# Two last groups of four tiles, own rows inside the loop, and normalization and row copies shared out differently, in a graph layer on one core

## The chip, the core and the metric

The kernel runs on one core of a Trainium2 chip. The core has TensorE (matrix products into PSUM), VectorE, ScalarE and GpSimd (arithmetic on SBUF; the first two also on PSUM), SyncE, which only issues DMAs here, and 16 DMA engines. In profile rows these are PE (PEld for its weight loads), DVE, ACT, POOL and SP; a name with a q, as SPq, is that engine's sequencer issuing a DMA. The engines run their own instruction streams and wait for one another on semaphores. The metric is the device time of one execution in microseconds.

## The reference

3125 nodes with 128 features, 103125 edges sorted by destination, 3 attributes an edge. Cut to what matters:

```python
h   = jnp.maximum(_layernorm(x, axis=-1), 0.0)
m   = jnp.concatenate([h[src], edge_w], axis=1)
t   = jax.nn.leaky_relu(m @ W1.T, negative_slope=0.01)
s   = jax.ops.segment_sum(t, dst, num_segments=n_nodes)
deg = jax.ops.segment_sum(ones, dst, num_segments=n_nodes)
h_N = s / jnp.maximum(deg, 1.0)[:, None]
out = x + jax.nn.relu(jnp.concatenate([h, h_N], axis=1) @ W2.T + b2)
```

## The kernel before, in words

**Head.** Nodes lie in 25 tiles of 128, in five chunks of five. VectorE takes the statistics of a chunk, ScalarE the root, VectorE normalizes tile by tile (L387); TensorE transposes (L640, `turn`), ScalarE applies relu into `h_t` (L312), TensorE projects with the first half of W1 (L655), ScalarE copies the result to `p_sb` (L330) and rounds it to bf16 (L331). SyncE stores `p_sb` to `proj` in DRAM, one store a chunk (L225). The projected rows are also split into three bf16 parts, `p_parts`: GpSimd (chunks 0 to 3) and VectorE (chunk 4) subtract the first part (L189), ScalarE and VectorE make the second and third.

SyncE's queue stands in this order: the loads of `x`, of the source list, of weights, indices and edges; then a wait for `narrowed` (VectorE turns the source list into 16 bits, L403), the store of that list to DRAM, a wait for that store, two loads of it spread over all partitions (`src_all`, L218), and only then the five stores of `proj`.

**Loop.** Edges go in 116 groups of 7 tiles of 128 edges. In each group six tiles are fetched from `proj` by GpSimd, one indirect DMA a tile (L273, "gather"), into `ring`, which has two slots; a slot is free again once TensorE has added it (`z_ready`). The seventh tile is "picked": VectorE makes one-hot matrices of its sources against all 25 node tiles (`hot_t`, L453), and TensorE multiplies them with the three parts (75 products, L678). A group's sum in PSUM is edge attributes (`edge_part`, L668), plus picks, plus gathered rows through an identity in f32 (`add_gathered`, L689). Then ScalarE scales by the slope (`low`, L342), VectorE takes the maximum (`leaky`, L502), and the result is split into three bf16 parts by turns: ScalarE t_high (L349), VectorE subtracts (L507), ScalarE t_middle (L351), VectorE t_low (L511). TensorE multiplies the parts with a one-hot of destinations in a window of 64 nodes (L715) and counts edges (L721), and VectorE adds both to `sums` (L487). Three semaphores order it: `parts_ready` (L511 done), `sums_ready` and `summed`. TensorE's order in a step g is: sum of gathered rows of g, products of group g-1, edge product and picks of g+1.

**Tail.** LATE is group 114, of 7 tiles, LAST is group 115, of one tile. The "own" rows, `h_t` times the first half of W2 (`own_part`, L698, four tiles a step), are made in seven steps placed around these two groups; ScalarE copies them to `u_sb` (L336) and GpSimd adds the bias (L285). The counts of LATE and LAST are added first (L492), TensorE transposes the 25 degrees (L778), VectorE inverts them (L611), and after the message sums of both groups TensorE multiplies `sums` with the second half of W2 (L790); ScalarE scales by the inverse degree (L377), VectorE and GpSimd add, clamp and add `x` (L630, L624, L291, L293), and the rows are stored.

Nothing but program order and semaphores sets the order of work; every engine's program is written out by hand.

## Time and profile before

| | us |
|---|---|
| median of the runs | 948.11 |
| runs | 947.67 to 948.62 |
| the profiled execution | 945.05 |
| its span, first to last instruction | 943.2 |
| busy PE / DVE / ACT / POOL | 837.5 / 783.6 / 345.5 / 691.3 |
| mean granted clock of TensorE | 0.981 |

TensorE's busy time is counted with pipelined matmuls, whose modelled ends overlap, so 89% busy does not say that it is at its limit. The POOL row counts only the gathers' own time; between two of them lie about 0.30 us that the profile calls "issue".

### The profile page before, as it was taken

The numbers are of one execution on the slowest core, as the hardware profiler recorded it, in microseconds if no ns is written. First come the engines' busy times: TensorE is split into PE (matmuls) and PEld (weight loads), VectorE is DVE, ScalarE is ACT, GpSimd is POOL, SyncE is SP. The second block draws the span as 40 slices with busy tenths as digits, with TensorE's granted clock in tenths as the row PEclk, the third lists the DMA queues.
The fourth block names the chain that finished last, engine by engine and source line by source line (L and its number), as shares of the span: only waits on it lengthen the run. The fifth ranks groups of instructions, "written<-read, shape, count | busy, mean of one in ns | idle before, by whom it ended". The sixth has DMA issues, their size and how long they took to land.

```text
span 943.2 us, 30743 instructions
## 1 busy us (share of the span) xinstructions
PE 837.5 (89%) x12742; PEld 717.7 (76%) x12742; DVE 783.6 (83%) x1151; ACT 345.5 (37%) x407; POOL 691.3 (73%) x717
## 2 busy tenths in 40 slices
PE   4689899899999899999899899999899999999975
PEld 3578777788787777788787787788787788788764
DVE  7888888788888888888888888888888888888844
ACT  3533333333333333333333333333333333333333
POOL 3877777777777777777777777777777777777743
PEclk9889999999999999999999999999999999999987
DMA  6422222222222222222222222222222222222202
GB/s 162 115 61 71 66 68 66 67 68 68 70 69 68 66 68 67 68 67 69 67 69 67 68 68 68 65 69 71 66 68 68 66 68 69 67 70 69 62 21 69
DMA packets 66417, 65.97 MB, mean 70 GB/s; under 512 B 29996, under 2 KB 54690, under 8 KB 66244
## 3 DMA queue, kind: packets, MB, share of 16 engines
q0 software_dynamic: 22112, 45.33, 17.4%
q1 hardware_dynamic: 43436, 17.90, 7.4%
q8 instruction: 129, 2.11, 0.9%
q10 hardware_dynamic: 696, 0.26, 0.1%
q14 instruction: 44, 0.36, 0.1%
HBM read 60.17 MB, written 3.27 MB: 67 GB/s over the span
## 4 chain that ended last, share of the span: by engine, by line
POOL 69%; issue 23%; DVE 3%; PE 2%; ACT 1%; DMA 1%; SPq 0%; DVEq 0%; POOLq 0%
POOL ring L273 68%; PE ps L698 1%; DVE norm L387 1%; DMA last_i<-src_last 1%; DVE ps L507 1%; ACT t_middle L351 0%; PE ps L790 0%; DVE u_sb L630 0%; PE ps L689 0%; SPq L201 0%; POOL norm L189 0%; DVE stats L393 0%; DMA ring<-proj,src_sb 0%; DVE ps L502 0%; ACT t_high L349 0%
## 5 line engine op out<-in xcount | busy, mean ns | idle before, releaser
L273 POOL DMA_INDIRECT ring<-proj,src_sb x691 | 662.4, 959 | 210.5 <-issue 210.5
L678 PEld LDWEIGHTS ps<-p_parts,hot_t 128*128 128x128 bf16 x8625 | 493.1, 98 | 23.8 <-issue 0.9
L678 PE MATMUL ps<-p_parts,hot_t 128*128 128x128 bf16 x8625 | 502.2, 219 | 0.0
L689 PE MATMUL ps<-ring,ident 128*128 128x512 f32 x462 | 181.6, 516 | 67.2 <-DMA ring<-proj,src_sb 66.9
L453 DVE TENSOR_TENSOR hot_t<-ps,node_of 128x3200 bf16<-128x3200 int16 x114 | 207.9, 1824 | 3.9
L342 ACT ACTIVATE low_sb<-ps 128x896 f32<-128x896 f32 x116 | 105.8, 912 | 282.5 <-PE ps L689 282.5
L511 DVE TENSOR_TENSOR t_low<-ps,t_middle 128x896 bf16<-128x896 f32 x116 | 125.9, 1085 | 83.6 <-ACT t_middle L351 83.6
L689 PEld LDWEIGHTS ps<-ring,ident 128*128 128x128 f32 x462 | 79.1, 191 | 141.7 <-DMA ring<-proj,src_sb 80.8
L502 DVE TENSOR_TENSOR ps<-ps,low_sb 128x896 f32<-128x896 f32 x116 | 126.5, 1091 | 47.9 <-ACT low_sb L342 30.2
L349 ACT CAST t_high<-ps 128x896 bf16<-128x896 f32 x116 | 104.4, 900 | 146.1 <-DVE ps L502 144.9
L351 ACT CAST t_middle<-ps 128x896 bf16<-128x896 f32 x116 | 104.4, 900 | 134.7 <-DVE ps L507 134.7
L507 DVE TENSOR_TENSOR ps<-ps,t_high 128x896 f32<-128x896 f32 x116 | 126.7, 1092 | 2.2 <-ACT t_high L349 2.2
L715 PE MATMUL ps<-hot,t_high 128*128 128x64 bf16 x806 | 83.7, 194 | 3.0 <-DVE t_low L511 3.0
L715 PE MATMUL ps<-hot,t_low 128*128 128x64 bf16 x806 | 83.8, 194 | 0.0
L715 PE MATMUL ps<-hot,t_middle 128*128 128x64 bf16 x806 | 83.8, 194 | 0.0
L715 PEld LDWEIGHTS ps<-hot,t_middle 128*128 128x128 bf16 x806 | 72.2, 99 | 12.7 <-issue 0.3
L715 PEld LDWEIGHTS ps<-hot,t_high 128*128 128x128 bf16 x806 | 73.5, 99 | 8.5 <-issue 4.1
L481 DVE TENSOR_TENSOR hot<-dst_n,columns 128x448 bf16<-128x448 int16 x116 | 72.8, 628 | 1.5 <-issue 1.1
L715 PEld LDWEIGHTS ps<-hot,t_low 128*128 128x128 bf16 x806 | 72.4, 99 | 0.0
L668 PE MATMUL ps<-w_split,e_split 126*128 126x512 bf16 x231 | 65.7, 365 | 5.9 <-DVE e_split L421 5.0
L721 PE MATMUL ps<-hot,ones_b 128*128 128x64 bf16 x806 | 42.6, 194 | 0.0
L421 DVE SCALAR_TENSOR_TENSOR e_rest<-e_raw,signs 126x128 f32<-126x128 bf16 x116 | 40.8, 352 | 0.0
(59 smaller groups left out, 305.9 us busy)
## 6 DMA issues: line engine op xcount, KB each, us to landing
ring<-proj,src_sb POOLq DMA_INDIRECT x691
e_raw<-edge_rows SPq DMA_DIRECT2D x116, 63.0 KB
src_all<-src_narrow SPq DMA_DIRECT2D x115, 32.0 KB
proj<-p_sb SPq DMA_DIRECT2D x5, 320.0 KB, 3.4
out<-norm SPq DMA_DIRECT2D x6, 256.0 KB
x_sb<-x SPq DMA_DIRECT2D x4, 320.0 KB, 4.5
w_raw<-w1b_rows SPq DMA_DIRECT2D x1, 441.0 KB
src_sb<-src_cols SPq DMA_DIRECT2D x1, 413.0 KB, 8.3
```

Of the source, the lines that this page charges most:

```text
L273: nc.gpsimd.indirect_dma_start(ring[:, s, t, :], None, proj, bass.IndirectOffsetOnAxis(ap=src_sb[:, g * TPG + t:g * TPG + t + 1], axis=0)) ...
L342: nc.scalar.mul(low_sb[:, s, 0:tiles * F], z_ps[s][:, 0:tiles * F], SLOPE).then_inc(low_done, 1)
L349: nc.scalar.copy(t_high[:, s, 0:tiles].rearrange("p t f -> p (t f)"), whole).then_inc(high_done, 1)
L351: nc.scalar.copy(t_middle[:, s, 0:tiles].rearrange("p t f -> p (t f)"), whole).then_inc(middle_done, 1)
L453: nc.vector.tensor_tensor(hot_t[:, g % HOTS], source.unsqueeze(1).to_broadcast([P, TILES, P]), node_of[:, :, :], ALU.is_equal).then_inc(ho ...
L481: return nc.vector.tensor_tensor(dst, dst_n[:, ds(g * TPG, TPG)].unsqueeze(2).to_broadcast([P, TPG, WIN]), columns[:, ds(at, WIN)].unsquee ...
L502: nc.vector.tensor_tensor(whole, whole, low_sb[:, s, 0:tiles * F], ALU.max).then_inc(t_ready, 1)
L507: nc.vector.tensor_tensor(whole, whole, t_high[:, s, 0:tiles].rearrange("p t f -> p (t f)"), ALU.subtract).then_inc(rest_ready, 1)
L511: nc.vector.tensor_tensor(t_low[:, s, 0:tiles].rearrange("p t f -> p (t f)"), z_ps[s][:, 0:tiles * F], t_middle[:, s, 0:tiles].rearrange(" ...
L678: last = nc.tensor.matmul(z_ps[s][:, DMA_TILES * F:TPG * F], hot_t[:, g % HOTS, c, :], p_parts[:, c, part, :], start=False, stop=False)
L689: last = nc.tensor.matmul(z_ps[s][:, lo:hi], ident[:, :], rows[:, lo:hi], start=False, stop=True)
L715: last = nc.tensor.matmul(dst[:, 0:WIN], part, one_hots[:, t, :], start=(t == 0 and n == 0), stop=(t == tiles - 1 and n == 2))
```

## The change

- Groups 0 to 113 stay as they are. The last 8 tiles are split into LATE and LAST of four tiles each, both gathered, none picked (before: seven and one). There are 692 gathers in place of 691 and 114 picked tiles in place of 115.
- For those two groups VectorE makes the parts alone (`end_parts`): maximum into SBUF, then two subtractions whose second operand is the upper half of the f32 number read as bf16. ScalarE only scales.
- Own rows are made one tile at a time in steps 2 to 26 of the loop. The bias is a second product, a row of ones with the bias row. GpSimd's bias additions are gone.
- In the head VectorE normalizes three tiles of a chunk and ScalarE two (`Identity` with scale and shift; VectorE makes the shift). VectorE copies the projected rows of chunks 2, 3 and 4 to `p_sb`; ScalarE rounds to bf16 from `p_sb`. The source list is narrowed in chunk 3 rather than 1. GpSimd begins its subtractions after VectorE's last normalization.
- The picked sources have four slots and are loaded up to three groups ahead. The source list is laid out in 57 rows of 256 rather than 116 of 128.

The diff, cut to its core:

```diff
-LAST_TILES = -(-(EDGES - (GROUPS - 1) * GROUP) // P)
+END_TILES = -(-EDGES // P) - (GROUPS - 2) * TPG
+LATE_TILES = -(-END_TILES // 2)
+LAST_TILES = END_TILES - LATE_TILES
+BY_ACT = 2
+KEPT_BY_DVE = 3
+AHEAD = 3
+SOURCE_SLOTS = 4
+OWN_FROM = 2
...
 SyncE
-            load_sources(0, 0)
-            load_sources(1, 1)
+            for g in range(AHEAD):
+                load_sources(g)
             for c in range(CHUNKS):
-                sp.wait_ge(proj_sb, c + 1)
+                sp.wait_ge(proj_sb[c], 1)
...
 GpSimd
+            pool.wait_ge(norm_done, CHUNKS * (TPC - BY_ACT))
...
-            for n in range(OUT_STEPS):
-                lo, hi = out_tiles(n)
-                pool.wait_ge(u_done, n + 1)
-                nc.gpsimd.tensor_tensor(u_sb[:, lo:hi, :], u_sb[:, lo:hi, :],
-                                        b2_all[:, :].unsqueeze(1).to_broadcast([P, hi - lo, F]), ALU.add).then_inc(u_biased, 1)
...
 ScalarE
+            def normalize(c):
+                act.wait_ge(shift_done, c + 1)
+                for t in range((c + 1) * TPC - BY_ACT, (c + 1) * TPC):
+                    nc.scalar.activation(norm[:, t, :], x_sb[:, t, :], ACT.Identity, bias=shift[:, t:t + 1],
+                                         scale=rstd[:, t:t + 1]).then_inc(norm_by_act, 1)
...
+            def keep_own(t):
+                act.wait_ge(u_ps, t + 1)
+                nc.scalar.copy(u_sb[:, t, :], own_ps).then_inc(u_done, 1)
...
             for g in range(1, LATE):
                 low(g, g % 2)
                 upper_parts(g, g % 2)
-            for n in range(U_BEFORE):
-                keep_u(n)
-            low(LATE, LATE % 2)
-            upper_parts(LATE, LATE % 2)
-            for n in range(U_BEFORE, U_STEPS):
-                keep_u(n)
-            low(LAST, LAST % 2, LAST_TILES)
-            upper_parts(LAST, LAST % 2, LAST_TILES)
+                if own_tile(g - 1) is not None:
+                    keep_own(own_tile(g - 1))
+            low(LATE, LATE % 2, LATE_TILES)
+            low(LAST, LAST % 2, LAST_TILES)
...
 VectorE
+            def keep_rows(c):
+                tiles = slice(c * TPC, (c + 1) * TPC)
+                dve.wait_ge(proj_ps, c + 1)
+                nc.vector.tensor_copy(p_sb[:, tiles, :], wide[2 + c % 2].rearrange("p (t f) -> p t f", f=F)).then_inc(proj_sb[c], 1)
...
+            def end_parts(n, g, s, tiles):
+                whole, rest = (a[:, n, 0:tiles].rearrange("p t f -> p (t f)") for a in (ends_t, ends_rest))
+                least = t_low[:, s, 0:tiles].rearrange("p t f -> p (t f)")
+                dve.wait_ge(low_done, g + 1)
+                if n == 0:
+                    dve.wait_ge(picked, PICKS)
+                nc.vector.tensor_tensor(whole, z_ps[s][:, 0:tiles * F], low_sb[:, s, 0:tiles * F], ALU.max).then_inc(t_ready, 1)
+                dve.wait_ge(t_ready, g + 1)
+                nc.vector.tensor_tensor(rest, whole, upper(whole), ALU.subtract).then_inc(rest_ready, 1)
+                dve.wait_ge(rest_ready, g + 1)
+                nc.vector.tensor_tensor(least, rest, upper(rest), ALU.subtract).then_inc(parts_ready, 1)
...
+            add_counts(0, LATE)
+            end_parts(0, LATE, LATE % 2, LATE_TILES)
+            add_counts(1, LAST)
             dve.sem_inc(all_counted, 1)
+            end_parts(1, LAST, LAST % 2, LAST_TILES)
...
 TensorE
+            def own_part(t):
+                if t > 0:
+                    pe.wait_ge(u_done, t)
+                nc.tensor.matmul(own_ps, h_t[:, t * P:(t + 1) * P], w2a_sb[:, :], start=True, stop=False)
+                nc.tensor.matmul(own_ps, ones_row[:, :], b2_row[:, :], start=False, stop=True).then_inc(u_ps, 1)
...
                 group(g - 1, 1 - s)
-                edge_part(g + 1, 1 - s)
-                pick(g + 1, 1 - s)
+                if g + 1 < LATE:
+                    edge_part(g + 1, 1 - s)
+                    pick(g + 1, 1 - s)
+                else:
+                    edge_part(LATE, 1 - s, LATE_TILES)
+                if own_tile(g) is not None:
+                    own_part(own_tile(g))
             edge_part(LAST, LAST % 2, LAST_TILES)
...
+            counts(0, LATE, LATE_TILES)
+            add_gathered(LATE, LATE % 2)
+            counts(1, LAST, LAST_TILES)
+            add_gathered(LAST, LAST % 2)
```

**In the order of instructions.** SyncE's queue in the head, from the source list's store on; before (`src_narrow` is the list in DRAM):

```order
L214 DMA src_narrow<-last_n 116x128
L218 DMA src_all<-src_narrow 128x128 x2
L225 DMA proj<-p_sb 128x5x128 x5
L218 DMA src_all<-src_narrow 128x128
L229 DMA e_raw<-edge_rows 126x128
```

and in the changed kernel:

```order
L247 DMA src_narrow<-last_n 57x256
L254 DMA src_all<-src_narrow 128x128 x3
L262 DMA proj<-p_sb 128x5x128 x5
L266 DMA e_raw<-edge_rows 126x128
L254 DMA src_all<-src_narrow 128x128
```

The third load of sources has moved ahead of the stores.

TensorE between the picks of a group and the sum of the next in the loop, before, and then in the changed kernel in a step with an own tile:

```order
L678 MATMUL ps<-p_parts,hot_t 128x128 [waits hott_ready]
L678 MATMUL ps<-p_parts,hot_t 128x128 x74
L689 MATMUL ps<-ring,ident 128x512 [waits gathered0]
L689 MATMUL ps<-ring,ident 128x256
```

```order
L732 MATMUL ps<-p_parts,hot_t 128x128 [waits hott_ready]
L732 MATMUL ps<-p_parts,hot_t 128x128 x74
L750 MATMUL ps<-w2a_sb,h_t 128x128 [waits u_done]
L751 MATMUL ps<-b_row,ones_row 128x128
L743 MATMUL ps<-ring,ident 128x512 [waits gathered0]
L743 MATMUL ps<-ring,ident 128x256
```

The own tile, with its wait for ScalarE's copy of the one before, stands ahead of the next sum.

VectorE in the tail (`counted`, `counts_ready`: the counts of a group), from the second group's counts on; the branches and the instructions for a wider window are left out. Before, and then in the changed kernel from the first group's parts on:

```order
L492 ISA [waits counted,counts_ready]
L492 TENSOR_TENSOR sums<-sums,ps 128x64
...
L502 TENSOR_TENSOR ps<-ps,low_sb 128x896 [waits low_done]
L507 TENSOR_TENSOR ps<-ps,t_high 128x896 [waits high_done]
L511 TENSOR_TENSOR t_low<-ps,t_middle 128x896 [waits middle_done]
L502 TENSOR_TENSOR ps<-ps,low_sb 128x128 [waits low_done]
L507 TENSOR_TENSOR ps<-ps,t_high 128x128 [waits high_done]
L511 TENSOR_TENSOR t_low<-ps,t_middle 128x128 [waits middle_done]
L609 TENSOR_SCALAR degree<-ps 128x25 [waits degree_ps]
```

```order
L560 TENSOR_TENSOR hot_t<-ps,low_sb 128x512 [waits picked,low_done]
L562 TENSOR_TENSOR hot_t<-hot_t 128x512 [waits t_ready]
L564 TENSOR_TENSOR t_low<-hot_t 128x512 [waits rest_ready]
L534 ISA [waits counted,counts_ready]
L534 TENSOR_TENSOR sums<-sums,ps 128x64
...
L560 TENSOR_TENSOR hot_t<-ps,low_sb 128x512 [waits low_done]
L562 TENSOR_TENSOR hot_t<-hot_t 128x512 [waits t_ready]
L564 TENSOR_TENSOR t_low<-hot_t 128x512 [waits rest_ready]
L660 TENSOR_SCALAR degree<-ps 128x25 [waits degree_ps]
```

The first group's parts have moved ahead of the second group's counts, and no part waits for ScalarE but through `low_done`. The buffers named `hot_t` there are those of the picks, used again.

## Rows read from the trace of the kernel before

**Rows 1.** The page: the chain's shares by engine, then the costliest group of instructions.
```profile
POOL 69%; issue 23%; DVE 3%; PE 2%; ACT 1%; DMA 1%; SPq 0%; DVEq 0%; POOLq 0%
...
L273 POOL DMA_INDIRECT ring<-proj,src_sb x691 | 662.4, 959 | 210.5 <-issue 210.5
```

**Rows 2.** The timeline of POOL: start us, us, what; first gather, 684th, last.
```profile
30.68 1.75 POOL L273 DMA_INDIRECT ring<-proj,src_sb  x1 [0.18 <-issue]
...
893.69 0.94 POOL L273 DMA_INDIRECT ring<-proj,src_sb  x1 [0.30 <-issue]
...
902.43 0.95 POOL L273 DMA_INDIRECT ring<-proj,src_sb  x1 [0.30 <-issue]
```

**Rows 3.** The timeline of the head: VectorE, SyncE's queue, ScalarE, GpSimd.
```profile
10.48 0.23 DVE L403 TENSOR_SCALAR last_n<-last_i 116x128 int16<-116x128 int32 x1 [1.27 <-DMA last_i<-src_last]
...
21.72 0.83 SPq L218 DMA_DIRECT2D src_all<-src_narrow  x2
22.59 4.83 SPq L225 DMA_DIRECT2D proj<-p_sb  x5
...
26.34 0.69 ACT L330 COPY p_sb<-ps 128x640 f32<-128x640 f32 x1 [0.29 <-PE ps L655]
...
24.43 6.07 POOL L189 TENSOR_TENSOR norm<-p_sb,p_parts 128x640 f32<-128x640 f32 x2 [3.34 <-ACT p_parts L331]
```

**Rows 4.** Line L225, the stores of the projected rows.
```profile
L225 SPq DMA_DIRECT2D proj<-p_sb x5: 360/428/597, 22.6 to 27.1; - x5
...
DMA to landing us min/median/max: 2.7/3.4/4.2
```

**Rows 5.** Windows of the head: busy by engine, PEclk, DMA share, GB/s.
```profile
19.00:20.00 1.00, 0.64 (x3) 0.42 (x3) 1.00 (x4) 0.52 (x1) 0.45 (x2) 1.00 0.24 86
...
28.00:29.00 1.00, 0.00 (x0) 0.00 (x0) 1.00 (x1) 1.00 (x3) 1.00 (x2) 1.00 1.05 311
```

**Rows 6.** The timeline of two groups near the end: TensorE, then ScalarE.
```profile
881.39 1.56 PE L689 MATMUL ps<-ring,ident 128*128 128x512 f32 x4 [0.32 <-DMA ring<-proj,src_sb]
...
884.00 4.35 PE L678 MATMUL ps<-p_parts,hot_t 128*128 128x128 bf16 x75
...
888.66 1.56 PE L689 MATMUL ps<-ring,ident 128*128 128x512 f32 x4 [0.31 <-DMA ring<-proj,src_sb]
...
894.41 0.91 ACT L351 CAST t_middle<-ps 128x896 bf16<-128x896 f32 x1 [1.17 <-DVE ps L507]
```

**Rows 7.** The chain of waits in order of time: start us, us, what.
```profile
878.52 2.83 DMA ring<-proj,src_sb
...
906.14 0.61 PE ps L715 x21
```

**Rows 8.** The timeline of the tail: VectorE, TensorE, ScalarE.
```profile
902.87 1.09 DVE L511 TENSOR_TENSOR t_low<-ps,t_middle 128x896 bf16<-128x896 f32 x1 [0.97 <-ACT t_middle L351]
...
910.66 0.22 DVE L492 TENSOR_TENSOR sums<-sums,ps 128x64 f32 x1 [0.43 <-DVE sums L492]
...
924.13 0.29 DVE L511 TENSOR_TENSOR t_low<-ps,t_middle 128x128 bf16<-128x128 f32 x1 [0.33 <-ACT t_middle L351]
...
928.96 0.69 DVE L630 TENSOR_TENSOR u_sb<-ps,u_sb 128x512 f32<-128x512 f32 x1 [3.38 <-ACT ps L377]
...
908.02 1.55 PE L689 MATMUL ps<-ring,ident 128*128 128x512 f32 x4
...
920.30 1.80 PE L778 MATMUL ps<-ident,sums 1*128 1x1 f32 x25
...
925.64 8.30 PE L790 MATMUL ps<-w2b_sb,sums 128*128 128x128 f32 x50 [0.82 <-DVE sums L492]
...
906.17 0.58 ACT L336 COPY u_sb<-ps 128x512 f32<-128x512 f32 x1 [0.31 <-PE ps L698]
```

**Rows 9.** Windows of the loop and the tail, for the granted clock.
```profile
180.00:190.00 10.00, 10.00 (x133) 7.86 (x132) 6.38 (x10) 3.11 (x4) 7.56 (x9) 0.84 0.24 65
...
914.00:916.00 2.00, 0.00 (x0) 0.00 (x0) 1.03 (x2) 1.29 (x3) 0.00 (x0) 0.50 0.00 0
```

275 lines of the change are left out of this document (143 added, 132 removed).

## The prediction

> **What bounds the kernel now.** I read the chain of waits first: 69% of it is GpSimd's gather line L273 and 23% is issue time [rows 1]. The group of that line says the same from the other side: 691 gathers are busy 662.4 us, and the 210.5 us of idle time before them is all "issue", so GpSimd never once waited for a ring buffer [rows 1]. The gathers start at 30.68 and the last one starts at 902.43 [rows 2], which is 871.75 / 690 = 1.263 us from start to start, and 6 x 1.263 = 7.58 us for a group. So the run is three pieces: 30.7 us ahead of the first gather, a gather-paced loop that this change leaves at six gathers a group, and what follows the last full group. Only the two ends can give much, and the loop can only lose.
>
> **The ends do not wait for what one would think.** In the head, the first gather needs all five stores of the projected rows. SyncE reaches them only at 22.59, behind two loads of sources that wait for the narrow source list; that list was written to the queue at about 10.7 and the first load of it goes out at 21.72 [rows 3], when the index loads queued ahead of it have drained (86 GB/s and a share of 0.24 at 19 to 20 us) [rows 5]. The last store is issued at 27.1 and lands in no less than 2.7 us [rows 4], so at 29.8; at 28 to 29 us the DMA engines are saturated (share 1.05, 311 GB/s) [rows 5]. Five stores are 5 x 128 x 2560 B = 1.64 MB, 5.2 us at that rate, just about the stretch in which they move. GpSimd's own subtractions of two chunks run from 24.43 to 30.50 [rows 3], and the first gather follows at 30.68. So two things end within 0.7 us of each other: the store stream at 29.8, GpSimd's work at 30.5.
>
> In the tail the last gather starts at 902.43 [rows 2] and lands some 2.8 us later, as one at 878.52 did [rows 7], but TensorE adds LAST's rows only behind the degree transposes of 920.30 to 922.10 [rows 8]. The order of work after group 113 sets the end, not the gathers.
>
> **The head, step by step.** ScalarE takes ten of 25 normalizations, VectorE's 1.27 us wait for the source list [rows 3] moves to a place where the list is there, and VectorE copies chunks 2 to 4 while ScalarE is busy. I take the last chunk to be in SBUF about 2 us before the 27.03 of now [rows 3]. That helps only if the stores wait for it. They don't: the list is written later (VectorE narrows it in chunk 3, some 4 us later by its new place), but still behind the index loads, so SyncE is free at about 21.7 as before; then it issues three source loads in place of two, at 0.83 / 2 = 0.42 us each [rows 3]. The stream starts 0.4 later and carries the same 1.64 MB: it ends at 30.1 or so, and no sooner. GpSimd's subtractions, which now wait for VectorE's last normalization, end well before that. First gather: 30.1 plus the 0.18 between the subtraction's end and the gather, 30.3 against 30.68. **Gain 0.4 us**, between -0.8 (list lands later, stream with gaps) and +1.2 (stream starts at once).
>
> The Trainium skill, "DMA: Bandwidth & Descriptors", section "Why a DMA increments its semaphore by 16 and not by 1", says that a queue of SyncE spreads a copy over the largest number up to 16 that divides the slowest dimension of both sides. By it the destination rows (116 partitions) sit on 4 engines, and the narrow list goes from 4 engines (116 rows) to 3 (57 rows). The thin 86 GB/s fits that; it says the list would stay behind the same slow engines, which speaks for 21.7. By the page's roughly 2 us for a small DMA, were nothing ahead of it, the list would be back by 17, and the head would gain some 4 us more; the 11 us of now [rows 3] speak against that.
>
> **The loop.** There is one gather more (692) and one pick less. Group g = 2 to 26 gets an own tile: two f32 products on TensorE and a 128x128 copy on ScalarE. TensorE's own work in a group is 6.96 us (from its sum of gathered rows at 881.39 to the end of the picks, 884.00 + 4.35) [rows 6]. An f32 product of 128 columns costs 0.26 us (a sixth of the 1.55 us that the sum of 768 columns takes [rows 8]), two of them 0.5; 7.46 is under 7.58. The new wait matters more: an own tile waits until ScalarE has copied the tile before, which stands after t_middle of the same group. From the sum's start at 888.66 to the end of t_middle is 894.41 + 0.91 - 888.66 = 6.66 us [rows 6]; with a copy of 0.27 (somewhat under half of the 0.58 for 512 columns [rows 8]), 0.1 for two signals and 0.5 of products the cycle is 7.5 us. Behind the waiting TensorE stand the next sum, and behind that ScalarE and VectorE. That is 0.05 to 0.1 us under the gathers' pace. GpSimd asks for a buffer only 8.8 us after the last gather of the group that used it, of which landing (2.83 [rows 7]) and summing (1.56) take 4.4, so some 4 us of lag can build up unseen; I count 3, since the run's start has less. **Cost 0**, up to 3 us if a cycle is 7.75. A stretch at a lower clock (0.84 granted at 180 to 190 us [rows 9]) costs TensorE some microseconds and cost GpSimd nothing there.
>
> **The tail.** The last gather of group 113 starts at 893.69 [rows 2], and its parts are ready at 902.87 + 1.09 = 903.96 [rows 8], in both kernels. From there the changed kernel does, with no own tiles and no GpSimd additions between:
> - the edge product of LAST and 28 products of group 113: 1.0 us at full clock (0.61 for 21 of them [rows 7]), 2.2 at half. TensorE idles from about 899 to 904 where it now picks, and now its clock is at half (0.50) after such a rest [rows 9]; I take half: 906.2.
> - four counts and LATE's sum of 512 columns: two thirds of 1.55 [rows 8] is 1.04, 2.1 at half: 908.4. LATE's gathers have landed long before.
> - ScalarE scales 128x512: 0.58, then 909.0 [rows 8].
> - VectorE makes LATE's three parts without ScalarE: three operations on 128x512 at 0.69 [rows 8] with two waits on itself: 2.1, so 911.2. Its one-hot of LAST is done before that.
> - LAST's counts: 0.22 and the branches, 0.75 in all as between 910.66 and 911.4 [rows 8]: 911.9.
> - three parts of LAST: 2.1, so 914.0. Its sum on TensorE (908.7 to 910.8 at half) and scaling are done by 911.4. The 25 transposes take 1.8 [rows 8] after 911.8, then LATE's products: about 914.1, just hidden.
> - from the last t_low's end to the first final product is now 925.64 - 924.42 = 1.22 [rows 8]; with twelve products for three I add 0.1: 915.3.
>
> Against 925.64 that is **10.3 us**. At full clock all through it would be 2 us more; with slips of half a microsecond at four places, 2 less. The final stage (943.2 - 925.64 = 17.56 us) is the same work. Its 25 tiles take TensorE 8.30 us [rows 8], 6.5 at 0.26 each, so a TensorE at full clock could give up to 1.8. I take 0.
>
> The Trainium skill, "TensorE: Matmul & The Clock Gate", section "Part 1: The HAM clock gate", says the array falls back to 1.2 GHz from 2.4 when it rests; the trace agrees with 0.50 [rows 9]. It speaks against moving work out of the tail, since what is left runs cold.
>
> **Sum.** Span 943.2 - 0.4 - 10.3 = 932.5. The profiled execution took 945.05, 1.85 more than its span, and lies 3.06 below the median of the timed runs, 948.11. I take the saving, 10.7, from the median: **937.4 us** (-1.1%).
>
> **Rivals.**
> A. The head gains for real: the list comes back early or the stream is denser than now, and the earlier rows count; 3 us more, 934.4. Against it: share 1.05 during the stores. Chance 0.08.
> B. The tail is bound by LAST's gathers alone: start 902.43 + 1.26, landed 2.8 later at 906.5, then 1.0 + 0.6 + 2.1 + 1.3: 911.5, 3.8 us more saved, 933.6. This needs TensorE and VectorE to have LATE done by then, which their order hardly allows. 0.08.
> C. The loop pays a little: a cycle of 7.7 to 7.9 us in the 25 own groups, less 3 us of cover: 1 to 5 us lost, 938.5 to 942.5. 0.10.
> D. Slower than before: TensorE rests for ScalarE's copy in every own group, its clock falls, and picks run at half. A group then takes some 4 us longer (its 4.35 us of picks twice over, less the 0.1 it has in hand). The saving of 10.7 and the cover of 3 are used up at 13.7 / 4, so from 4 groups at half clock on; at 5 of 25 the time is 948.1 - 10.7 - 3 + 20 = 954.4. For it: one such stretch at 180 to 190 [rows 9]. Against it: TensorE waited for gathers in most groups of now at full clock, and the new rests are no longer. 0.06.
>
> **Chances and range.** Forecast 0.68, whose own range is 935 to 940; A 0.08, B 0.08, C 0.10, D 0.06. The range 933.5 to 941.0 takes in A, most of C, and half of B; what is left out is about 0.15. A measurement tells 0.2% (1.9 us) from no change. Faster 0.91, same 0.04 (the bad end of C), slower 0.05.
>
> **What would show it.** First gather within 0.5 us of 30.3, with the fifth store landing last before it; no GpSimd idle time other than issue; TensorE's cycle 7.4 to 7.6 us in groups 2 to 26; 21 to 22 us from the start of group 113's last gather to the first final product (now 31.95); the three VectorE operations at 0.6 to 0.7 each. It is wrong if GpSimd waits for z_ready in the loop, if the stores start before 22, or if LATE's sum waits for a gather.

## The result, and the profile after

The changed kernel takes 943.15 us (median of 4 timed runs, 942.33 to 943.56) beside 948.37 us (947.67 to 949.55) for the kernel before: ratio 0.9943, 95% interval 0.9925 to 0.996. It is faster by 0.57% (5.2 us), where 1.1% (10.7 us) was forecast; 943.15 lies above the 941.0 at which my range ended. Measured again beside other kernels it came out at 0.9933 (0.9915 to 0.995).

The page of the changed kernel, the chain's shares by engine and the group of the gathers, answering to [rows 1]:

```profile
POOL 70%; issue 23%; DVE 2%; PE 2%; ACT 1%; DMA 1%; ACTq 0%; DVEq 0%; POOLq 0%
...
L307 POOL DMA_INDIRECT ring<-proj,src_sb x692 | 670.7, 969 | 215.2 <-issue 210.6
```

The chain looks as before, GpSimd and issue. But the mean gather takes 969 ns and not 959 (662.4 / 691): the one added gather accounts for 1.0 us of the 8.3 us of added busy time; the rest is gathers that take longer, 2.3 us of it the first one alone. The timeline of POOL shows where, in the head and at the end:

```profile
30.62 4.01 POOL L307 DMA_INDIRECT ring<-proj,src_sb  x1 [4.59 <-DMA proj<-p_sb]
...
41.18 0.94 POOL L307 DMA_INDIRECT ring<-proj,src_sb  x1 [0.30 <-issue]
...
900.50 0.94 POOL L307 DMA_INDIRECT ring<-proj,src_sb  x1 [0.31 <-issue]
```

The first gather starts where it did, but takes 4.01 us (1.75 before, [rows 2]); the last one of group 113, at 893.69 before [rows 2], starts at 900.50. The tail, VectorE and then TensorE, answering to [rows 8]:

```profile
910.88 1.09 DVE L551 TENSOR_TENSOR t_low<-ps,t_middle 128x896 bf16<-128x896 f32 x1 [0.97 <-ACT t_middle L383]
...
918.04 0.69 DVE L560 TENSOR_TENSOR hot_t<-ps,low_sb 128x512 f32<-128x512 f32 x1 [2.18 <-ACT low_sb L375]
...
919.49 0.69 DVE L564 TENSOR_TENSOR t_low<-hot_t 128x512 bf16<-128x512 f32 x1
...
922.41 0.69 DVE L564 TENSOR_TENSOR t_low<-hot_t 128x512 bf16<-128x512 f32 x1
...
904.20 1.56 PE L743 MATMUL ps<-ring,ident 128*128 128x512 f32 x4 [0.57 <-DMA ring<-proj,src_sb]
...
912.03 0.61 PE L720 MATMUL ps<-w_split,e_split 126*128 126x512 bf16 x1 [5.23 <-DVE t_low L551]
...
915.29 2.08 PE L743 MATMUL ps<-ring,ident 128*128 128x512 f32 x2
...
920.93 2.82 PE L835 MATMUL ps<-ident,sums 1*128 1x1 f32 x25 [1.48 <-DVEq L656]
...
925.56 6.61 PE L846 MATMUL ps<-w2b_sb,sums 128*128 128x128 f32 x50 [0.42 <-DVE sums L534]
```

The balance of the two profiled executions, in us:

| piece | before | after | gained | forecast |
|---|---|---|---|---|
| to the first gather | 30.68 | 30.62 | 0.06 | 0.4 |
| to group 113's last gather | 863.01 | 869.88 | -6.87 | 0 |
| to the first final product | 31.95 | 25.06 | 6.89 | 10.3 |
| final stage | 17.56 | 16.14 | 1.42 | 0 |
| span | 943.2 | 941.7 | 1.50 | 10.7 |

The profiled execution of before is 3.3 us below its own median and that of after 0.4 above (943.56), so a difference of 1.5 between the profiles stands for 5.2 between the medians. The forecast column has a loop cost of 0 and the 10.7 of the sum.

The 1.42 us of the final stage are not the change's. The products there took 8.30 us with the clock at 0.50 for the first four us and more, and 6.61 with the clock at 1.00 after two (granted clock of the stage 0.69 and 0.82). Over all traces of the experiments below the stage takes either 16.3 to 16.8 or about 17.6 us, in versions of both kernels: 16.74 for the changed kernel run again, about 17.6 for six of its versions (own60, spread4, k128, inter, top, peak), 16.76 for a version of the kernel before (pad1).

### The profile page after: what moved, and what is told of

It is laid out like the page before. It is cut to its first block, busy times and chain, and to the rows that moved or that the text cites. A ratio compares the mean times of both kernels' runs of the same rounds, so it can differ in the third digit from the quotient of the medians.

```text
span 941.7 us, 30687 instructions
## 1 busy us (share of the span) xinstructions
PE 848.6 (90%) x12714; PEld 722.7 (77%) x12714; DVE 778.8 (83%) x1147; ACT 345.8 (37%) x428; POOL 689.1 (73%) x712
## 4 chain that ended last, share of the span: by engine, by line
POOL 70%; issue 23%; DVE 2%; PE 2%; ACT 1%; DMA 1%; ACTq 0%; DVEq 0%; POOLq 0%
POOL ring L307 70%; ACT ps L409 0%; DMA ring<-proj,src_sb 0%; DMA x_sb<-x 0%; PE ps L743 0%; DVE norm L675 0%; PE ps L707 0%; PE ps L835 0%; DMA proj<-p_sb 0%; PE ps L769 0%; DVE p_sb L443 0%; DVE u_sb L680 0%; DVE stats L427 0%; PE ps L846 0%; DVE w_rest L450 0%
## 5 line engine op out<-in xcount | busy, mean ns | idle before, releaser
L307 POOL DMA_INDIRECT ring<-proj,src_sb x692 | 670.7, 969 | 215.2 <-issue 210.6
L743 PE MATMUL ps<-ring,ident 128*128 128x512 f32 x460 | 184.4, 524 | 57.3 <-DMA ring<-proj,src_sb 56.9
L375 ACT ACTIVATE low_sb<-ps 128x896 f32<-128x896 f32 (+1 forms) x116 | 105.8, 912 | 289.6 <-PE ps L743 289.6
L547 DVE TENSOR_TENSOR ps<-ps,t_high 128x896 f32<-128x896 f32 x114 | 125.3, 1099 | 1.0 <-ACT t_high L381 1.0
L523 DVE TENSOR_TENSOR hot<-dst_n,columns 128x448 bf16<-128x448 int16 x116 | 71.7, 618 | 1.9 <-issue 1.7
L460 DVE SCALAR_TENSOR_TENSOR e_rest<-e_raw,signs 126x128 f32<-126x128 bf16 x116 | 41.3, 356 | 0.0
```

Of the source, the lines that this page charges most:

```text
L307: nc.gpsimd.indirect_dma_start(ring[:, s, t, :], None, proj, bass.IndirectOffsetOnAxis(ap=src_sb[:, g * TPG + t:g * TPG + t + 1], axis=0)) ...
L375: nc.scalar.mul(low_sb[:, s, 0:tiles * F], z_ps[s][:, 0:tiles * F], SLOPE).then_inc(low_done, 1)
L523: return nc.vector.tensor_tensor(dst, dst_n[:, ds(g * TPG, TPG)].unsqueeze(2).to_broadcast([P, TPG, WIN]), columns[:, ds(at, WIN)].unsquee ...
L547: nc.vector.tensor_tensor(z_ps[s], z_ps[s], t_high[:, s].rearrange("p t f -> p (t f)"), ALU.subtract).then_inc(rest_ready, 1)
L743: last = nc.tensor.matmul(z_ps[s][:, lo:hi], ident[:, :], rows[:, lo:hi], start=False, stop=True)
```

## Where the loop lost time: TensorE's step and the gathers

In the 25 groups with an own tile, but for the first few, TensorE's rows repeat every 7.71 us. Its timeline in one of them, with ScalarE's two rows ahead of the pair:

```profile
134.96 0.91 ACT L383 CAST t_middle<-ps 128x896 bf16<-128x896 f32 x1 [1.17 <-DVE ps L547]
135.76 0.27 ACT L387 COPY u_sb<-ps 128x128 f32<-128x128 f32 x1
...
131.82 4.35 PE L732 MATMUL ps<-p_parts,hot_t 128*128 128x128 bf16 x75
136.08 0.49 PE L750 MATMUL ps<-w2a_sb,h_t 128*128 128x128 f32 x2
136.50 0.48 PE L751 MATMUL ps<-b_row,ones_row 1*128 1x128 f32 x2
136.91 1.56 PE L743 MATMUL ps<-ring,ident 128*128 128x512 f32 x4
```

From one sum (129.20, which is 136.91 less 7.71) to the end of t_middle at 135.87 are 6.67 us, as the prediction had it (6.66). The copy ends only 0.16 later, the pair follows 0.05 after it, but takes 0.83 from start to start and not 0.5. Six unstretched gathers take 7.49. The steps are longer, and yet GpSimd waits for nothing but issue:

```profile
132.33 0.95 POOL L307 DMA_INDIRECT ring<-proj,src_sb  x1 [0.30 <-issue]
133.58 1.07 POOL L307 DMA_INDIRECT ring<-proj,src_sb  x1 [0.30 <-issue]
134.96 1.03 POOL L307 DMA_INDIRECT ring<-proj,src_sb  x1 [0.30 <-issue]
...
133.22 0.62 DVE L523 TENSOR_TENSOR hot<-dst_n,columns 128x448 bf16<-128x448 int16 x1
133.82 1.10 DVE L547 TENSOR_TENSOR ps<-ps,t_high 128x896 f32<-128x896 f32 x1
134.83 0.34 DVE L460 SCALAR_TENSOR_TENSOR e_split<-e_rest,signs 126x128 f32<-126x128 bf16 x1
```

Two gathers of the six take 1.07 and 1.03 us. They are the ones that start while VectorE runs the compare L523 (0.26 us of it are left) and the split L460 (0.21 left), both with two inputs in SBUF. The gather at 132.33, in which the compare begins only at 133.22, takes 0.95. 0.13 + 0.09 are the 0.22 us by which the step exceeds 7.49.

The whole timeline of the changed kernel says the same. Of the 8th to the 684th gather 114 take 0.98 us or more, and 113 of them start while a compare or a split has more than 0.15 us to run (130 start so). Of 141 in which such an operation begins only later, one is stretched; of 388 that start inside an operation with one input in PSUM, such as L547, none is. In the kernel before 79 start so and 66 gathers are stretched.

The distance from ScalarE's multiply by the slope in group g to the first gather of group g + 2, which is 4.67 us in some half of the groups of before, stays at 2.78 in the own groups from group 4 on, without any wait. So the "cover" was not there as I had counted it. Theory S, as I wrote it into the expectations: a gather is stretched while VectorE runs an operation with both inputs in SBUF. By the counts above "while" is too wide: it is the start of the gather that must fall into the operation. Theory P: TensorE's step of 7.71 sets the phase at which that happens, and so the gathers' pace.

The Trainium skill, "SBUF — State Buffer", section "SBUF: two separate sides", says that VectorE and GpSimd share one pair of ports, and that a VectorE operation with two SBUF inputs holds it for the whole instruction against a GpSimd operation that reads SBUF. A gather reads its indices (`src_sb`) from SBUF. The rows agree in who stretches whom, and in the length in part: the gather at 133.58 had 0.26 us of the compare before it and lost 0.13. Whether it is the reading of the indices that waits, no run here shows.

## The experiments

All ratios are to the kernel before, run on the same chip in turn. The experiments ran in four batches on four chips, in which the kernel before took 946.28 (spread4 to headold), 949.46 (pad, warm, best, hotps), 947.71 (pad1, k128, inter, top) and 949.82 us (bhot, peak, again); so compare ratios, not medians, across batches. The column "7th" is the start of the 7th gather; "own" is the time from it to the 163rd, "rest" from there to the 684th (the last of group 113), and "tail" from that to the first final product, each from the profiled execution.

| kernel | median us | ratio (95%) | 7th | own | rest | tail |
|---|---|---|---|---|---|---|
| before | 948.37 | 1 | 39.46 | 198.36 | 655.87 | 31.95 |
| after | 943.15 | 0.9943 (0.9925-0.996) | 41.18 | 200.29 | 659.03 | 25.06 |
| again | 942.78 | 0.9933 (0.9915-0.995) | 41.23 | 199.74 | 659.18 | 24.31 |
| spread4 | 940.58 | 0.9932 (0.9908-0.9957) | 41.26 | 197.51 | 657.78 | 24.61 |
| own60 | 941.67 | 0.9945 (0.9928-0.9961) | 41.00 | 197.41 | 660.36 | 24.20 |
| nobias | 938.73 | 0.9918 (0.9888-0.9948) | 41.26 | 197.24 | 657.42 | 23.70 |
| headold | 943.42 | 0.9966 (0.9952-0.9981) | 42.51 | 200.33 | 657.79 | 24.30 |
| pad | 948.63 | 0.9998 (0.9985-1.0011) | 39.30 | 198.87 | 659.16 | 31.75 |
| pad1 | 951.93 | 1.0055 (1.0035-1.0075) | 38.65 | 197.65 | 658.73 | 34.31 |
| k128 | 940.42 | 0.9929 (0.9912-0.9945) | 41.23 | 197.39 | 657.04 | 23.84 |
| warm | 942.27 | 0.9921 (0.9907-0.9934) | 41.23 | 199.75 | 659.00 | 23.72 |
| best | 941.24 | 0.9904 (0.9887-0.9921) | 40.88 | 197.11 | 657.76 | 23.81 |
| hotps | 935.41 | 0.9848 (0.9834-0.9861) | 41.21 | 197.32 | 654.33 | 24.05 |
| bhot | 939.65 | 0.9900 (0.9884-0.9915) | 39.51 | 195.44 | 652.47 | 32.09 |
| inter | 941.48 | 0.9939 (0.9922-0.9956) | 38.51 | 200.12 | 659.05 | 24.47 |
| top | 934.18 | 0.9860 (0.9838-0.9881) | 41.29 | 196.00 | 655.60 | 23.42 |
| peak | 932.10 | 0.9813 (0.9795-0.9831) | 38.52 | 198.25 | 654.57 | 22.97 |

**Where the own tiles stand, and the bias product.** spread4 puts them into every fourth step, own60 into groups 60 to 84, nobias leaves the second product out, and with it b2 from the result.

```diff
-            return g - OWN_FROM if 0 <= g - OWN_FROM < TILES else None
+            return (g - OWN_FROM) // 4 if g >= OWN_FROM and (g - OWN_FROM) % 4 == 0 and g < OWN_FROM + 4 * TILES else None
...
-OWN_FROM = 2
+OWN_FROM = 60
...
-                nc.tensor.matmul(own_ps, ones_row[:, :], b2_row[:, :], start=False, stop=True).then_inc(u_ps, 1)
```

> The changed kernel, with an own tile in every fourth step (2, 6, 10 ... 98) instead of in 25 steps in a row. Theory P (pace): in a row of own steps TensorE needs 7.71 us a step, the gathers fall into that pace because VectorE's operations stretch them, and the 25 steps cost about 25 x 0.2 = 4 to 5 us; with three free steps after each own step nothing adds up, so the kernel is 3 to 5 us faster than the changed one (938 to 940), and gathers of 1.03 to 1.08 us no longer come in every group between 55 and 240 us. Rival N (own steps are free, the longer loop is chance or comes from the head): 943 as the changed kernel.

> The changed kernel, with the same 25 own tiles in steps 60 to 84 instead of 2 to 26. Theory P: same time as the changed kernel within 1 us (943), with TensorE's step at 7.71 us and the first two gathers of each group stretched between groups 60 and 84, and not in groups 4 to 26. Rival N: the stretched gathers stay where they were, at 60 to 240 us, as they come from what the head leaves behind.

> The changed kernel without the second product of an own tile, the row of ones with the bias row: b2 is left out of the result. Theory P: TensorE's step in the own groups falls from 7.71 to 6.88 + 0.42 = 7.30 us, below the gathers' 7.49, so they keep their own pace: 3 to 5 us faster than the changed kernel. A rival W, in which the wait for ScalarE's copy sets the step (its end is 6.88 us after the sum's start): 6.88 + 0.42 too, the same; what tells P from W is whether TensorE waits for u_done in the rows. Rival N: no difference.

Twenty-five own steps in a row cost 2.3 to 3.0 us of "own" (200.29, and 199.74 in again, against 197.24 to 197.51); in own60 "rest" is the longest of all, 660.36, the step in its own groups is again 7.71 and the distance stands still at 4.15. Spread out, or with one product in place of two, the cost in "own" is gone. In the timed runs it isn't shown: I expected 3 to 5 us from spread4 and from nobias, their ratios give 1.0 and 2.4, and the intervals overlap with the changed kernel's. The profiles' pieces and the repetition in "again" carry the reading.

**The head.** headold takes four edits of the head back: the shares of normalization and of row copies, the place of the narrowing, and GpSimd's wait. The third source load stays ahead of the stores.

```diff
-BY_ACT = 2
-KEPT_BY_DVE = 3
+BY_ACT = 0
+KEPT_BY_DVE = 0
...
-            pool.wait_ge(norm_done, CHUNKS * (TPC - BY_ACT))
```

> The changed kernel with the head of before: VectorE normalizes all five tiles of a chunk, ScalarE copies all rows, the source list is narrowed in chunk 1, GpSimd does not wait for the last normalization. Theory H: the new head lets VectorE's operations with two SBUF inputs run one behind the other over the first gather, which takes 4.0 us for 1.75; the old head gives back 1.5 to 2 us, with the first gather at 30.5 to 31 and the seventh 1.7 us earlier than in the changed kernel (941 to 942). Rival: the new head is worth 1 us or more after all, and the kernel gets slower (944 or more).

The rival came, not theory H: the head's edits are worth some 0.2 to 0.3% (0.9966 against 0.9943 and 0.9933; its interval overlaps with the first of them only): without them the first gather starts at 31.75 and the 7th at 42.51. The long gather is there too, as the second one, by the timeline of POOL in headold:

```profile
31.75 1.47 POOL L306 DMA_INDIRECT ring<-proj,src_sb  x1 [2.19 <-DMA proj<-p_sb]
33.52 3.69 POOL L306 DMA_INDIRECT ring<-proj,src_sb  x1 [0.30 <-issue]
```

So the long gather comes without these edits too. inter moves one operation of VectorE out from behind the third parts of the projected rows (L482, four in a row from 30.57 to 33.59 in the changed kernel).

```diff
+            one_hot_sources(1)
             for c in range(1, CHUNKS):
                 third_part(c)
-            one_hot_sources(1)
```

> The changed kernel with VectorE's second one-hot compare of sources (one input in PSUM, 1.82 us) moved from behind the last four of its third parts to in front of them, so that the row of operations with two SBUF inputs no longer covers the first gather. Theory S: the first gather takes 1.0 to 2.5 us instead of 4.0, the 7th starts at 39.5 to 40.5 (now 41.18), unless the four third parts then stretch the second gather by the same 2 to 3 us; if no picks of group 0 come late, time 0 to 1.7 us under the changed kernel's. Rival (the first gather is long for another reason, as the landing of its indices): 4.0 us as before.

The timeline of POOL in inter:

```profile
30.47 1.26 POOL L307 DMA_INDIRECT ring<-proj,src_sb  x1 [4.40 <-DMA proj<-p_sb]
32.03 0.96 POOL L307 DMA_INDIRECT ring<-proj,src_sb  x1 [0.30 <-issue]
33.29 0.94 POOL L307 DMA_INDIRECT ring<-proj,src_sb  x1 [0.30 <-issue]
34.54 1.16 POOL L307 DMA_INDIRECT ring<-proj,src_sb  x1 [0.31 <-issue]
```

The row of third parts on VectorE, in the changed kernel and then in inter:

```profile
30.57 3.02 DVE L482 TENSOR_TENSOR p_parts<-norm,p_parts 128x640 bf16<-128x640 f32 x4
```

```profile
32.59 3.03 DVE L482 TENSOR_TENSOR p_parts<-norm,p_parts 128x640 bf16<-128x640 f32 x4
```

The first gather takes 1.26 us and the 7th comes at 38.51, 2.7 us earlier and sooner than I expected (39.5 to 40.5). So the place of the row made the 4.01. But the same row now lies over the gathers at 33.29 and 34.54 and costs them 0.22 us together, which theory S as I had it does not explain. The long gathers started 0.05 us (changed kernel) and 0.16 us (headold, row at 33.36) behind the row's start. Why the whole row held those, and not the two that started further inside it, stays open. The profile keeps the 2.7 us to the last full group (897.68 against 900.50), but the medians hardly differ (0.9939), so in the timed runs this gain isn't shown for inter alone.

**The price of a pair on TensorE.** pad adds two equal float32 products with 128 rows of weights to every step of the kernel before from group 2 on, pad1 the pair with the single-row bias product. The edit of pad1:

```diff
+                if g >= 2:
+                    nc.tensor.matmul(ps[:, 6, 0:F], h_t[:, 0:P], w2a_sb[:, :], start=True, stop=False)
+                    nc.tensor.matmul(ps[:, 6, 0:F], b2_all[0:1, :], b2_all[0:1, :], start=False, stop=True)
```

> The kernel before, in which TensorE makes two extra float32 128x128 products in every step of the loop from group 2 on (their sums are not used, so the result is the reference's). Theory P (two such products cost TensorE 0.83 us and its step becomes 7.7 us, which the gathers, stretched by VectorE's operations, follow without waiting): steps of 7.7 us in all 110 groups, the loop from the 7th to the 684th gather 15 to 20 us longer than before's 854.2, GpSimd's idle time in front of the gathers still only issue, time 962 to 970 us. Theory C of the prediction (a cover of 3 to 4 us takes the step's excess first, and after that GpSimd waits for TensorE's semaphore z_ready): about 12 to 16 us longer, with some 0.2 us a group of idle time in front of the gathers put down to PE.

> The kernel before with the pair as the changed kernel has it, in every step of the loop from group 2 on: a float32 product with 128 rows of weights and one with a single row of weights (1*128), accumulated in one place of PSUM, not used. It differs from the run with two independent 128-row products, where the pair took 0.50 us from start to start and the loop stayed as before's. Theory K (the single-row product is what costs: its weights are loaded only once the product ahead has ended, and so are those of the product behind it): pair 0.83 us, step 7.70 us in all 110 groups, GpSimd waiting for nothing but issue or up to 0.3 us a group for PE, loop 15 to 25 us longer, time 964 to 974. Rival W (the wait for ScalarE's u_done ahead of the pair, which this kernel does not have, is what costs): pair about 0.50, time as before's.

TensorE's timelines, of pad and then of pad1:

```profile
407.61 0.66 PE L762 MATMUL ps<-w2a_sb,h_t 128*128 128x128 f32 x4
408.11 1.46 PE L689 MATMUL ps<-ring,ident 128*128 128x512 f32 x4
```

```profile
414.28 0.44 PE L762 MATMUL ps<-w2a_sb,h_t 128*128 128x128 f32 x2
414.65 0.48 PE L763 MATMUL ps<-b_all 1*128 1x128 f32 x2
415.07 1.56 PE L689 MATMUL ps<-ring,ident 128*128 128x512 f32 x4
```

My numbers missed in both: I expected 962 to 970 and 964 to 974 us, and the ratio shows no change for pad and 0.55% for pad1. In pad the pair takes 0.50 from start to start, just the prediction's price, and at that price it is free in 112 groups. In pad1 it takes 0.79; the step is 7.58 in nearly all groups (without the wait for the copy that the changed kernel has) and one gather a group takes 1.03. "own" and "rest" show little loss there (856.4 us together, 854.2 in before); the distance falls to 1.65, and 2.4 us of TensorE's lag come out in the tail (34.31 against 31.95). The profiled execution of pad1 is 4.1 us below its median, so its pieces understate what the pair cost.

k128 gives the bias product 128 rows of weights.

```diff
-        b2_row = sb("b2_row", [1, F])
-        ones_row = sb("ones_row", [1, P])
+        b2_row = sb("b2_row", [P, F])
+        ones_row = sb("ones_row", [P, P])
...
-            act.dma_start(b2_row[:, :], b2).then_inc(b2_in, 16)
+            act.dma_start(b2_row[0:1, :], b2).then_inc(b2_in, 16)
```

> The changed kernel with the bias product made of 128 rows of weights (a matrix of ones by a 128x128 matrix whose first row is b2 and whose others are zero) instead of one row; the result is the reference's. Theory K: the pair takes 0.50 to 0.65 us, TensorE's step in own-row groups falls from 7.71 under 7.55, the distance from a group's first gather to the multiply by the slope two groups before goes back to 3.5-4.7 us as before, loop from the 7th to the 163rd gather 197 to 198.5 (now 200.29), time 2 to 3 us under the changed kernel's (0.991 to 0.993 of before). Rival W: pair 0.83, nothing changes.

TensorE's timeline of k128 in an own group:

```profile
141.06 0.49 PE L752 MATMUL ps<-w2a_sb,h_t 128*128 128x128 f32 x2
141.39 0.39 PE L753 MATMUL ps<-b_row,ones_row 128*128 128x128 f32 x2
141.67 1.56 PE L745 MATMUL ps<-ring,ident 128*128 128x512 f32 x4
```

The loads of the second product's weights (PEld), of k128 and then of the changed kernel:

```profile
141.28 0.30 PEld L753 LDWEIGHTS ps<-b_row,ones_row 128*128 128x128 f32 x2
```

```profile
136.50 0.29 PEld L751 LDWEIGHTS ps<-b_row,ones_row 1*128 1x128 f32 x2
```

The pair falls to 0.61 us. The weights of the second product now load at 141.28, 0.11 us ahead of it; the single row's loaded only at 136.50, with the product itself. "own" falls to 197.39. Theory K holds for the pair and for "own": the single row cost more than 128 rows, and the 6.88 us from a sum to the pair with its 0.61 make 7.49, the gathers' own pace. The ratio, 0.9929, lies where I expected it, but not clear of the changed kernel's (0.9943 and 0.9933).

The Trainium skill, "TensorEngine Tiling (Array Packing)", section "Key Properties", says that a change of the tiling mode drains TensorE. The gaps on both sides of the single-row product would fit it; whether this is that change, no run here shows.

**VectorE's compare and the gathers.** hotps copies a group's seven destinations to PSUM and lets the compare read them there. bhot is the same edit in the kernel before.

```diff
+            near = [ps[:, 7, 400 + 4 * n:404 + 4 * n] for n in range(2)]
...
+                nc.vector.tensor_copy(near[g % 2], dst_n[:, g * 8:(g + 1) * 8].bitcast(fp32)).then_inc(near_done, 1)
...
-                one_hot(hot[:, 1 - s], g + 1, following).then_inc(hot_ready, 1)
+                one_hot_near(hot[:, 1 - s], g + 1, following).then_inc(hot_ready, 1)
```

> The changed kernel, in which VectorE copies each group's seven destination columns to PSUM (128x4 words) and its one-hot compare reads that copy, so that only one of its two inputs lies in SBUF; the result is the reference's. Theory S (a gather is stretched while VectorE runs an operation with both inputs in SBUF): the gathers that fell under the compare go back from 1.03-1.08 to 0.94 us, the extra time over 0.944 us of all gathers falls from 16 to 8-12 us; in the own-row groups TensorE still steps by 7.71 us, the gathers gain on it and the distance from a group's first gather to the multiply by the slope two groups before falls under 2.78 us until they wait for z_ready; time 0 to 3 us under the changed kernel's. Rival (the gathers are held by something else, such as the ring of descriptors): gathers of 1.03-1.08 us and a distance of 2.78 us as before, time the same or up to 1 us longer for the copies.

> The kernel before with the destinations of the one-hot compare read from PSUM, the mend that took 9 us off the changed kernel (0.9848 against 0.9943 of before). Theory G (the compare stretches a gather in nearly every group of either kernel, also in the groups without own-row tiles, so the changed kernel's loss there is not of its making): 6 to 9 us off before, ratio 0.990 to 0.993, the gathers' extra time over 0.944 us each falls from 8.8 to under 4 us, the average step of the loop from 7.57 to 7.50-7.54 us. Theory O (the mend only takes back what the changed kernel's own-row groups had added): before loses 0 to 2 us, ratio 0.998 to 1.

The timelines of hotps in an own group, POOL and VectorE:

```profile
184.58 0.95 POOL L308 DMA_INDIRECT ring<-proj,src_sb  x1 [0.52 <-PE ps L759]
...
187.08 0.94 POOL L308 DMA_INDIRECT ring<-proj,src_sb  x1 [0.30 <-issue]
...
192.29 0.94 POOL L308 DMA_INDIRECT ring<-proj,src_sb  x1 [0.52 <-PE ps L759]
...
186.30 0.15 DVE L543 COPY ps<-dst_n 128x4 f32<-128x4 f32 x1
...
186.82 0.61 DVE L547 TENSOR_TENSOR hot<-ps,columns 128x448 bf16<-128x448 int16 x1
```

This is the clearest run. The compare takes as long as before (0.61), the gather at 187.08 starts inside it and takes 0.94, and no gather of the group is stretched. In the whole trace 36 gathers start inside the compare and none is stretched; the gathers' time over 0.944 us each sums to 6.3 us, against 16.3 in the changed kernel (I had expected 8 to 12). Now the gathers gain on TensorE's 7.71 steps, the distance shrinks from 4.2 to 0.24 within some 18 groups, and only then GpSimd waits for z_ready, with 0.52 in front of the group's first gather in place of 0.30. That is the cover of 3 to 4 us as the prediction had drawn it, in a kernel without the collision. The gain was beyond what I expected (up to 3 us): 0.9848 against 0.9943 and 0.9933, 8 to 9 us. bhot gives as much, 0.9900, theory G: its gathers' time over 0.944 us each sums to 2.3 us against 8.8 in before, and from the 7th to the 684th gather it takes 847.91 against 854.23. The compare stretched gathers in both kernels; the own groups only made it steady. And the own groups are not free in hotps either: their 25 steps exceed 7.49 by 5.5 us in all, more than the distance had, and GpSimd waits for TensorE at 12 gathers.

**The clock in the tail.** warm puts 75 unused products where TensorE waits for t_low. best is warm with the tiles spread as in spread4.

```diff
+            for n in range(75):
+                nc.tensor.matmul(ps[:, 6, F:2 * F], hot_t[:, (PICKS - 1) % HOTS, n % TILES, :], p_parts[:, n % TILES, 0, :],
+                                 start=True, stop=True)
             edge_part(LAST, LAST % 2, LAST_TILES)
```

> The changed kernel with 75 bfloat16 products that nothing uses, put in front of the edge products of the last group, where TensorE waits for VectorE's t_low. If the half granted clock of 912 to 926 us follows from TensorE's idle 5.2 us ahead of it, the clock stays at 1.00 there, the product pairs of the last two groups and the 25 degree transposes take their full-clock times (1.80 instead of 2.82 us), and the tail from the last full group's last gather to the first final product goes from 25.06 to about 22.5 us; time 1.5 to 3 us under the changed kernel's, 940 to 942 us. If the clock is a matter of the chip at that moment and not of TensorE's idling, nothing changes (943).

> Both at once: the own-row tiles go to every fourth step (2, 6, 10, ... 98) instead of 25 in a row, and the 75 unused products keep TensorE busy in front of the last group's edge products. Sum of the parts if they don't overlap: 940.6 of the spread tiles, less 1.5 to 3 of the clock: 937.5 to 939 us. If the clock has nothing to do with the idle, 940.6.

Windows of the changed kernel and then of warm: stretch, its length, busy time (x count) of PE, PEld, DVE, ACT, POOL, then PEclk, DMA share, GB/s.

```profile
909.00:912.00 3.00, 0.00 (x0) 0.00 (x0) 2.01 (x2) 0.91 (x1) 2.26 (x3) 0.69 0.16 44
912.00:916.00 4.00, 3.26 (x34) 2.37 (x35) 1.04 (x3) 0.00 (x0) 0.00 (x0) 0.50 0.08 20
```

```profile
909.00:912.00 3.00, 1.84 (x27) 1.36 (x24) 1.45 (x2) 0.91 (x1) 1.89 (x2) 1.00 0.16 44
912.00:916.00 4.00, 2.81 (x39) 1.84 (x40) 1.04 (x3) 0.39 (x1) 0.00 (x0) 1.00 0.06 16
...
920.00:924.00 4.00, 3.58 (x43) 3.41 (x43) 2.21 (x6) 0.00 (x0) 0.00 (x0) 0.50 0.00 0
```

VectorE's ends of group 113 and of LATE in warm:

```profile
910.33 1.09 DVE L551 TENSOR_TENSOR t_low<-ps,t_middle 128x896 bf16<-128x896 f32 x1 [0.97 <-ACT t_middle L383]
...
917.69 0.69 DVE L564 TENSOR_TENSOR t_low<-hot_t 128x512 bf16<-128x512 f32 x1
```

Kept busy, TensorE keeps its clock over group 113's products and the sums of LATE and LAST (1.00 where it was 0.50), and a sum of 512 columns takes 1.12 and not 2.08. From the end of group 113's t_low to the end of LATE's are 6.96 us in warm and in best, against 8.21 in the changed kernel and 8.03 to 8.21 in all its versions without the 75 products. Then TensorE idles 2.5 us and the transposes run at 0.50 all the same (2.76 us). The tail is 1.3 us shorter than in the first profile of the changed kernel and 0.6 shorter than in again; I had expected 2.5. The ratio, 0.9921, is not clear of 0.9943 and 0.9933. best came to 0.9904, about the sum of its parts by ratio, though not the 937.5 to 939 us that I expected.

**Together.** top joins hotps, k128 and warm; peak joins hotps, inter and warm. again is the changed kernel once more.

> The changed kernel with three mends at once: the destinations of the one-hot compare read from PSUM (alone 0.9848 of before), the bias product with 128 rows of weights, and the 75 unused products in front of the last group's edge products (alone 0.9921). If the gains of each over the changed kernel's 0.9943 add up (0.0095, 0.002, 0.0022): 0.980 to 0.983 of before, 930 to 933 us, with the own-row groups at the pace of the gathers (7.49 us) and no wait of GpSimd for PE. If the first already uses up what the second gives, 0.983 to 0.985.

> The changed kernel with three mends: the destinations of the compare in PSUM, VectorE's second one-hot compare of sources ahead of the third parts (first gather 1.3 instead of 4.0 us), and the 75 unused products ahead of the last edge products. If the head's 2.7 us hold to the end: 930 to 932 us, 0.980 to 0.982 of before. If TensorE's 7.71 us of the own-row groups, now begun with less distance (0.24 us, GpSimd waiting for PE), eats them: 933 to 934, 0.984.

> The changed kernel once more, unaltered, beside the two others. The ratio should come out at 0.9925 to 0.996 as in the first measurement, and its profile should show the 7.71 us steps and the distance of 2.78 us again if they belong to the kernel; if the loop's 859.3 us were that one execution's, the loop comes out nearer to 855.

top gives no more than hotps alone (0.9860, the intervals overlap), and misses the 0.980 to 0.983 that I expected as well as the 0.983 to 0.985. Its "own" is 1.3 us shorter than that of hotps and its "rest" 1.3 longer; what moved them stays open. The 75 products did not hold the clock to the end in top and peak: it fell to 0.50 before LAST's sum was done (in top 0.86 from 906 to 908, 0.50 from 908 to 910), and the 6.96 us of warm were 7.75 and 7.80 there. peak is the fastest version, 932.10 us, 0.9813 (0.9795 to 0.9831), 1.9% faster than before and 1.2% faster than the changed kernel. Its 7th gather is 2.7 us earlier than in hotps, of which "own" takes 0.9 back (198.25 against 197.32), GpSimd waiting for PE at 17 gathers.

## Why the prediction was right or wrong

The sign was right and the saving was half of what I forecast. Three terms of the sum failed, in the first profile of the changed kernel by these sizes: the tail, forecast at 10.3 us, gave 6.9 (3.4 short); the loop, put at 0, lost 1.9 us in the own groups (2.3 to 3.0 against the versions without the row of slow steps); and the gathers of group 0, whose length I had not priced, lost 1.8. The gain of 0.4 in the head came to 0.06. None of the three signs that I had named for being wrong came: GpSimd never waited for z_ready, the stores started at 22.45, and no sum of LATE waited for a gather. Step by step:

- **What bounds the kernel** was right as far as it went: the gathers' pace. But I took 1.263 us per gather as a constant. It is 1.25 plus what VectorE's operations add, and bhot shows that this part was 6 us of the kernel before.
- **Head, gain 0.4.** The first gather came at 30.62, not 30.3, behind the stores as predicted (4.59 us of wait for the store of p_sb). A step that failed stands behind it: nothing in my sum asked how long the first gather takes. It took 4.01 us, because it started just behind the start of VectorE's four third parts, and the 7th gather is 1.7 us later than before. inter takes that back. The added wait of GpSimd did no harm.
- **Loop, cost 0.** This term failed, as rival C had it, but by another way. The cycle by ScalarE was put at 7.5 with 0.5 for the pair; the pair measured 0.83 and the cycle 7.71. My 0.26 for a product was right for equal weights of 128 rows (0.50 for pad's pair), low for k128 (0.61) and wrong for a single row. The other parts of the cycle were near: 6.67 us to the end of t_middle (6.66), and 0.21 for copy and signals, where I had 0.37. The "cover" of 3 us was then to absorb the excess. Without the collision it does so for some 16 groups (hotps, then GpSimd waits); in the changed kernel the gathers slowed to 7.71 within four groups. Of the profiles' 6.87 us, 1.78 lie ahead of the 7th gather, 1.93 in "own", and 3.16 in "rest".
- The 3.16 in "rest" are for a good part the profiled execution of before, which was quick: pad, whose median is that of before, has 659.16 there as the changed kernel has (659.03, 659.18). The gathers' time over 0.944 us each points the same way: 4.2 us in "rest" for before, 7.7 for pad, 7.6 for the changed kernel. That is argued; there is no second profile of before.
- **Tail, gain 10.3.** It measured 6.9, with the same steps in the same order. The 3.4 lie in three places. First, I took group 113's parts to be ready as long after its last gather as before, 10.27 us, and got 11.47 (911.97 less 900.50): 1.2 lost. TensorE's sum of that group starts at 904.20, 3.70 us after the gather, where it was 2.49. That lag is in every version of the changed kernel with two products in an own tile (t_low 10.8 to 11.8 us after the gather) and not in nobias (10.29); what carries it over the groups between stays open. Second, from there to the end of LATE's t_low (920.18) I had 7.2 and got 8.2; 0.58 of it is "issue" of TensorE between the counts of group 113 and of LATE, which I had left out. Third, from the end of LAST's t_low (923.10) to the first final product (925.56) I had 1.3 and got 2.5: the transposes took 2.82 at half clock, which I had at 1.8 and hidden, and they end at 923.75 with the degrees and LATE's and LAST's products behind them. VectorE's three operations were 0.69 each, as predicted. The half clock ahead of LATE's sum was predicted too, and warm shows that TensorE's idle ahead of it made it.
- **Final stage, 0.** 1.42 us were gained: the 25 products (50 matmul rows) in 6.61 us and not 8.30 [rows 8], the upper part of what I had named as possible. It is luck of the two profiled executions, as both lengths occur in versions of both kernels, and nothing speaks against the 0.
- **Rivals.** D did not come: the granted clock was 1.00 over all own groups. B and A did not come. Of C the size was right (1 to 5 us), its chance of 0.10 was too small. What a tail edit alone or a head edit alone gives in the kernel before wasn't tried.

## What to carry to other kernels

Where GpSimd issues indirect DMAs and sets the pace, look at the spread of one gather's duration and not only at its mean, and lay beside it what VectorE runs at the moment when the gather starts: an operand moved to PSUM was worth more here than the whole change. Slack between two engines is only a cover if the leading engine isn't slowed by the phase of the following one; the mark is a distance that stands still with no wait. Price a product by one of its own shape: here a product with a single row of weights cost more than one with 128.

## What I had not expected of the hardware

- A gather of 0.94 us grew, in the own groups, mostly to 1.03 to 1.08 when it started inside one VectorE operation with two SBUF inputs (0.34 to 0.62 us), and elsewhere in the loop to as much as 1.39. Where the operation began later in the gather, one of 141 grew.
- The first gather grew to 4.01 beside a row of four third parts without a gap (3.02 us); two gathers that started further inside the same row in inter took 0.94 and 1.16.
- The gathers fell into step with TensorE (7.71 us, 7.58 in pad1) with no wait in any row.
- A float32 pair of products took 0.50 us with equal weights of 128 rows, 0.61 with different ones, 0.79 to 0.83 with a single-row second.
- TensorE's clock fell to 0.50 during the 5.2 us of idling ahead of 912 us, and with 75 products in that gap it stayed at 1.00 up to the sum of LAST in warm and best, not in top and peak.
